# Computing only the chosen experts of each token in seven of eight batches

**Profiler page.** One profiled execution on the slowest core, in us unless ns is written; L12 is line 12 of the kernel. 1 busy time (PEld: TensorE's weight loads), 2 busy tenths in 40 slices (PEclk: granted clock), 3 DMA queues, 4 the chain that ended last, 5 costly groups with the idle time before them and its releaser, 6 DMA issues.

```text
span 508.5 us, 17009 instructions
## 1 busy us (share of the span) xinstructions
PE 447.2 (88%) x7192; PEld 276.3 (54%) x7192; DVE 313.6 (62%) x743; ACT 239.9 (47%) x442; POOL 174.3 (34%) x198
## 2 busy tenths in 40 slices
PE   3567889999799997999799997999899997997697
PEld 2255756566446664566445664566445654565343
DVE  3958297546784496646784396546875397634546
ACT  3435554654437452654436452654426452563350
POOL 3010001640466014640357014550257114630264
PEclk9989999999999998999989998999989998999789
DMA  6592037300922047300822028210732019000001
GB/s 166 190 250 90 6 97 163 99 17 1 228 56 97 15 113 168 98 16 1 220 63 98 15 80 201 77 34 4 192 90 98 15 50 221 15 25 12 1 10 41
DMA packets 37151, 43.66 MB, mean 86 GB/s; under 512 B 4408, under 2 KB 32992, under 8 KB 36576
## 3 DMA queue, kind: packets, MB, share of 16 engines
q1 hardware_dynamic: 36240, 42.68, 31.6%
q10 hardware_dynamic: 848, 0.00, 0.1%
HBM read 11.69 MB, written 4.19 MB: 31 GB/s over the span
## 4 chain that ended last, share of the span: by engine, by line
PE 60%; DVE 15%; DMA 8%; SPq 6%; ACT 5%; issue 3%; POOL 1%; DVEq 0%; POOLq 0%; ACTq 0%
PE ps L478 31%; PE ps L540 7%; DMA q_op<-qs 7%; PE ps L521 7%; PE ps L497 5%; PE ps L549 3%; SPq L297 3%; PE ps L381 3%; DVE st L928 2%; DVE res L1065 2%; SPq L282 2%; DVE mx L950 2%; DVE ks L880 1%; ACT cT L699 1%; DVE y L912 1%
## 5 line engine op out<-in xcount | busy, mean ns | idle before, releaser
L478 PE MATMUL ps<-eT,y2T 128*128 128x512 f16 x768 | 194.3, 394 | 0.8 <-DVE ls L962 0.8
L478 PEld LDWEIGHTS ps<-eT,y2T 128*128 128x128 f16 x768 | 69.9, 100 | 76.7 <-issue 11.1
L734 ACT ACTIVATE e_in<-ps,gs 128x256 f32<-128x256 f32 x184 | 74.7, 469 | 37.0 <-PE ps L478 35.9
L766 ACT ACTIVATE pf<-ps 128x1024 f32<-128x1024 f32 x64 | 65.0, 1019 | 29.9 <-PE ps L521 28.8
L950 DVE TENSOR_REDUCE mx<-ps 128x4 f32<-128x384 f32 x128 | 63.0, 545 | 19.1 <-PE ps L497 19.0
L1191 POOL TENSOR_TENSOR ve<-mv,epst 128x4 f32<-128x4 f32 x16 | 3.2, 202 | 202.4 <-DVE mv L936 161.6
L1028 DVE SCALAR_TENSOR_TENSOR acc<-ps,gs,acc 128x256 f32<-128x256 f32 x72 | 34.8, 484 | 42.7 <-PE ps L478 41.4
L497 PE MATMUL ps<-k_op,q_op 128*32 128x96 f16 x2048 | 36.7, 215 | 17.4 <-DMA q_op<-qs 16.8
L497 PEld LDWEIGHTS ps<-k_op,q_op 128*32 128x32 f16 x2048 | 26.8, 100 | 38.4 <-DMA q_op<-qs 18.9
L540 PE MATMUL ps<-pf,vv 128*32 128x64 f32 x2048 | 42.1, 222 | 3.4 <-DVE att L1010 1.8
L540 PEld LDWEIGHTS ps<-pf,vv 128*32 128x32 f32 x2048 | 31.7, 109 | 20.8 <-ACT pf L766 11.1
(11 more groups left out here) (125 smaller groups left out, 626.8 us busy)
## 6 DMA issues: line engine op xcount, KB each, us to landing
k_op<-ks SPq DMA_DIRECT2D x48, 256.0 KB
q_op<-qs SPq DMA_DIRECT2D x24, 256.0 KB
c_in<-in_ctx SPq DMA_DIRECT2D x8, 512.0 KB, 5.2
x_in<-in_x SPq DMA_DIRECT2D x8, 512.0 KB, 4.3
vv<-vv SPq DMA_DIRECT2D x8, 512.0 KB, 4.6
out<-acc SPq DMA_DIRECT2D x32, 128.0 KB, 2.1
vv<-vv SPq DMA_DIRECT2D x8, 384.0 KB, 6.6
e_in<-in_L_ffn_expert_w SPq DMA_DIRECT2D x1, 2048.0 KB, 12.5
```

Source lines behind the costliest of these rows:

```text
L478: mm = pe.matmul(ps[:, bank, :], y2T[:, a, k, t * P:(t + 1) * P], eT[:, w, k, e * 512:(e + 1) * 512], start=m == 0, stop=m == 5)
L734: a = act.activation(tmp[:, t % 3 % 2, e, q * D:(q + 1) * D], ps[:, expert_bank(j, t, e), q * D:(q + 1) * D], ACT.Copy, scale=gs[:, t, 2 * ...
L766: act.activation(pf[:, u % 3, :], src, ACT.Exp, scale=1.0 / SC).then_inc(s_pf, 1)
```

**Timings so far.**

| what | value |
|---|---|
| median of 3 runs | 511.62 us (508.46 to 515.82) |
| the profiled execution's own time | 510.2 us, span 508.5 us |
| TensorE matmul busy | 447.2 us (88%) |
| of it the expert products | 194.3 us |
| VectorE, ScalarE, GpSimd busy | 313.6, 239.9, 174.3 us |
| moved by DMA | 43.66 MB |
| chain that ended last | TensorE 60%, VectorE 15%, DMA 8%, ScalarE 5% |
| granted TensorE clock, mean | 0.97 |

**Reference program.**

```python
x = x + tanh(g_xattn) * xattn(layernorm(x), ctx, ctx, ...)   # 16 heads, a window of 64 tokens back
y = layernorm(x)
gates = softmax(einsum('bsh,eh->bse', y, gate_w) + gate_b)
top_gates, top_idx = top_k(gates, 2)
expert_out = einsum('bsh,eoh->bseo', y, expert_w) + expert_b          # 8 experts, 256 to 256
selected = take_along_axis(expert_out, top_idx[..., None], axis=2)
x = x + tanh(g_ffn) * (selected * top_gates[..., None]).sum(axis=2)
```

**Modification.** The change leaves the last batch's experts as they were. For the other seven, the gates give each token two experts; TensorE counts the tokens of each expert, VectorE works out the rows (`rows`), and GpSimd scatters each token's normalised row (fp16 high and low parts, 1 KB) twice into a table in HBM sorted by expert, at 128-row tiles of which at most 15 are needed. The tiles are loaded back in four parts, turned by TensorE, copied by ScalarE, multiplied by the weights of their one expert (read at a column offset from a register) and written to HBM; GpSimd gathers two rows per token and VectorE adds them. The tiles are handled in eight pairs: pairs 0 to 4 in the next batch's tail, pairs 5 to 7 in the first pass after it, none in the second pass. The probabilities have two buffers instead of three, and the loops over batches are unrolled on all engines.

```diff
-        pf = sb("pf", [P, 3, 2 * 512])
+        pf = sb("pf", [P, 2, 2 * 512])
...
         @block.sync
+            def reload(j, c):
+
+                q, tiles = NC * j + c, slice(4 * c, min(4 * c + 4, NT))
...
+                sp.wait_ge(n_sc, 16 * 2 * TP * (j + 1))
+                after(sp, s_tt, 2 * (q - 1))
+                sp.dma_start(ysp[:, q % 2, 0:tiles.stop - tiles.start, :], ysc[:, :].rearrange("(p s) d -> p s d", s=NT)[:, tiles, :]).then_inc(n_ys[q % 2], 16)
+
+            def write(j, n):
+
+                u, tiles = NU * j + n, slice(2 * n, min(2 * n + 2, NT))
+                sp.wait_ge(s_re, u + 1)
...
         @block.tensor
+            def slots_turned(j, n):
+
+                u, q = NU * j + n, NC * j + n // 2
...
+                if n % 2 == 0:
+                    pe.wait_ge(n_ys[q % 2], 16 * (q // 2 + 1))
+                after(pe, s_te, u)
+                for s in tiles_of(n):
+                    for m in range(4):
+                        mm = pe.transpose(ps[:, 0, s % 2 * D:(s % 2 + 1) * D].bitcast(F16)[:, m * P:(m + 1) * P],
+                                          ysp[:, q % 2, s % 4, m * P:(m + 1) * P], ident16[:, :])
+                mm.then_inc(s_tt, 1)
+
+            def slots_product(j, n):
+
+                u = NU * j + n
+                if n == 0:
...
+                    pe.wait_ge(s_ei, j + 1)
+                    expert_at[:] = [pe.value_load(eid[0:1, m:m + 1], min_val=0, max_val=(E - 1) * D) for m in range(NT)]
+                pe.wait_ge(s_te, u + 1)
+                after(pe, s_re, u)
+                for s in tiles_of(n):
+                    o = ps[:, 1, s % 2 * D:(s % 2 + 1) * D]
+                    cols = bass.ds(expert_at[s], D)
+                    pe.matmul(o, wsrow[:, :], ebs[:, cols], start=True, stop=False)
+                    for k in range(KC):
+                        for a, w in PASSES:
+                            mm = pe.matmul(o, yspT[:, u % 2, s % 2, (a * KC + k) * P:(a * KC + k + 1) * P], eT[:, w, k, cols],
+                                           start=False, stop=(k, a) == (KC - 1, 1))
+                mm.then_inc(s_mm, 1)
+
+            def slots(j, n):
+
+                if n == 0:
+                    slots_turned(j, 0)
+                if n + 1 < NU:
+                    slots_turned(j, n + 1)
+                slots_product(j, n)
...
+                    if g in (4, 8):
+                        older(4 + g // 4)
                     if g == 11:
-                        expert(0, 3)
                         max_transposes(i, 0)
...
+                        older(7)
...
                 max_transposes(i, 1)
                 second_pass(i, 0)
-                expert(1, 2)
                 second_pass(i, 1)
-                expert(1, 3)
...
                 if more:
-                    expert(3, 2)
                     for k in range(KC):
                         y1_transposes(i + 1, k)
-                else:
-                    expert(3, 0)
+                newer(0)
                 output_projection(i)
...
                 if more:
                     project_k(i + 1)
                     project_q(i + 1)
-                expert(3, 3)
...
+                newer(1)
+                newer(2)
...
         @block.scalar
+            def slots_copied(j, n):
+
+                u, w = NU * j + n, D * (min(2 * n + 2, NT) - 2 * n)
+                act.wait_ge(s_tt, u + 1)
+                after(act, s_mm, u - 1)
+                act.activation(yspT[:, u % 2, :, :].rearrange("p s d -> p (s d)")[:, 0:2 * w], ps[:, 0, 0:w].bitcast(F16), ACT.Copy).then_inc(s_te, 1)
+
+            def slots_result(j, n):
+
+                u, w = NU * j + n, D * (min(2 * n + 2, NT) - 2 * n)
+                act.wait_ge(s_mm, u + 1)
+                after(act, n_ow[u % 3], 16 * (u // 3))
+                act.activation(obuf[:, u % 3, :, :].rearrange("p s d -> p (s d)")[:, 0:w], ps[:, 1, 0:w], ACT.Copy, scale=1.0 / WS).then_inc(s_re, 1)
...
         @block.vector
+                    if i and g == 8:
+                        rows(i - 1)
...
         @block.gpsimd
+            def scatter(j):
+
+                pool.wait_ge(s_ix, j + 1)
+                pool.wait_ge(s_ys, j + 1)
...
+                for n in range(2):
+                    for t in range(TP):
+                        pool.indirect_dma_start(ysc[:, :], bass.IndirectOffsetOnAxis(ap=idx[:, j % 2, TP * n + t:TP * n + t + 1], axis=0),
+                                                y2hl[:, t, :], None).then_inc(n_sc, 16)
...
+            def batch(i):
+                more = i < LAST
                 residual(i)
+                if i >= 1:
+                    scatter(i - 1)
...
+                if i >= 2:
+                    gather(i - 2)
                 pool.wait_ge(s_mv2, i + 1)
                 deviation(i, mv2, 1, rs2, c_ln2, s_rs2)
```

More of the change, by code:

```diff
@@ L311, in max_rows, with store, store_last @@
                     sp.dma_start(q_op[r:r + 1, :, cols], mxT[:, part, cols]).then_inc(n_mr[half], 16)
-            def store(j, t, last=False):
-                if t == 2 or last and t == 3:
-                    sp.wait_ge(s_add, E * (j + 1) + E * (t - 2))
-                else:
-                    sp.wait_ge(s_fin, 3 * j + (3, 4, 0, 5)[t])
-                sp.dma_start(tok(out, j)[:, t, :], acc[:, t, :]).then_inc(n_out, 16)
-            def batch(i, experts, more):
+            def reload(j, c):
+                q, tiles = NC * j + c, slice(4 * c, min(4 * c + 4, NT))
+                if j == 0 and c == 0:
+                    sp.wait_ge(s_wl, NPREP)
+                sp.wait_ge(n_sc, 16 * 2 * TP * (j + 1))
[5 more added lines that the diff above has]
+                if n == 0:
+                    after(sp, n_ga, 16 * 2 * TP * j)
+                sp.dma_start(osc[:, :].rearrange("(p s) d -> p s d", s=NT)[:, tiles, :], obuf[:, u % 3, 0:tiles.stop - tiles.start, :]).then_inc(n_ow[u % 3], 16)
+            def store(j):
+                sp.wait_ge(s_fn, TP * (j + 1))
+                sp.dma_start(tok(out, j), xr[:, j % 4, :, :]).then_inc(n_out, 16)
+            def store_last(t):
+                if t >= 2:
+                    sp.wait_ge(s_add, 1 + E * (t - 1))
+                else:
+                    sp.wait_ge(s_fin, 1 + t)
+                sp.dma_start(tok(out, LAST)[:, t, :], xr[:, LAST % 4, t, :]).then_inc(n_out, 16)
+            def batch(i):
+                more = i < LAST
+                if i >= 2:
+                    write(i - 2, 4)
+                    write(i - 2, 5)
                 max_rows(i, 0)
@@ L344, in _ @@
                 sp.dma_start(eb3[r * E:(r + 1) * E, :], ebp[:, part, :]).then_inc(n_eb3, 16)
[L345 to L348, removed]
+            sp.wait_ge(s_ebl, 1)
+            sp.dma_start(ebd[:, :, :], ebp[:, :, :]).then_inc(n_eb, 16)
+            sp.wait_ge(s_pc, POOL_CONSTS)
+            for c in range(5):
+                sp.dma_start(ysc[:, :].rearrange("(p s) d -> p s d", s=NT)[:, 3 * c:3 * c + 3, :],
+                             obuf[:, :, 0, :].bitcast(F16)).then_inc(n_zs, 16)
+            for i in range(B):
+                if i == 1:
+                    sp.wait_ge(n_eb, 16)
+                    sp.wait_ge(s_wl, NPREP)
+                    sp.dma_start(ebs.rearrange("r (e d) -> r e d", e=E), ebd[:, :, :].rearrange("e r d -> r e d")).then_inc(n_eb, 16)
+                batch(i)
+            for n in range(4, NU):
+                write(LAST - 1, n)
+            store(LAST - 2)
+            store(LAST - 1)
             for t in range(TP):
-                store(B - 1, t, last=True)
-            sp.wait_ge(n_out, 16 * TP * B + 16)
+                store_last(t)
+            sp.wait_ge(n_out, 16 * (LAST + TP))
         @block.tensor
         def _(pe):
+            expert_at = []
             def prep(n):
@@ L481, in expert_product, with count @@
                 mm.then_inc(s_mo, 1)
+            def count(j):
+                pe.wait_ge(s_sel, j + 1)
+                out, total = ps[:, 3, 0:TP * E], ps[:, 3, TP * E:(TP + 1) * E]
+                for t in range(TP):
+                    for n in range(t):
+                        pe.matmul(out[:, t * E:(t + 1) * E], ones[:, :], sel16[:, n, :], start=n == 0, stop=False)
+                    pe.matmul(out[:, t * E:(t + 1) * E], upper[:, :], sel16[:, t, :], start=t == 0, stop=True)
+                for t in range(TP):
+                    mm = pe.matmul(total, ones[:, :], sel16[:, t, :], start=t == 0, stop=t == TP - 1)
+                mm.then_inc(s_cum, 1)
@@ L514, in second_pass @@
                     pe.wait_ge(n_mr[u // TP], 32 * (i + 1))
+                if u == 0:
+                    after(pe, s_ix, i)
                 if u >= 2:
@@ L569, in gate_logits, with batch, older, newer @@
                 mm.then_inc(s_lg, 1)
[L571 to L576, removed]
+            def batch(i):
+                more = i < LAST
+                def older(n):
+                    if i >= 2:
+                        slots(i - 2, n)
```

(185 more changed lines are left out.)

290 lines of the change are left out of this document (168 added, 122 removed).

**Estimate beforehand.** TensorE was taken to bound the two attention passes, with the tail's end hanging on copies, norms and stacking DMAs. Net plus 3.5 to 4 us in seven batches, 28 us, and a few at the end gave 540 us, range 495 to 605.

**Effect.** New time over old: 1.243, so slower.

The changed kernel takes 637.04 us (median of 4 runs, 634.1 to 641.02) against 513.48 us: a ratio of 1.243, 95% interval 1.230 to 1.255. It is 124 us slower.

A forecast was written before the change was run, and what follows sets the result against it.

The forecast's parts named there:

- Fifteen register loads also stand there, with no row to price them: Tail, TensorE: the loads stand where it waits on a 1024-wide ScalarE copy of about 1.0 us; no size given.
- The second pass loses its products: minus 7 us: Second attention pass: without expert products it takes some 16 us, as in batch 0, against 23.3.
- The first pass stays: plus 0.5 us: First attention pass: three tile pairs replace six products, but VectorE gets the row computation between the maxima; plus 0.5 us.
- The tail gains about 10 us: Tail: 70 matmuls 8.1 us, transposes up to 5.4, less two products 2.9; about 10 if 2.7 us idle fills with waits.
- Scattering may arrive late for the tail: Tail: GpSimd scatters start only after the rows are found, may come late and push it further; no size given.
- The sum without the loads, 540 us: Whole kernel: plus 3.5 to 4 us in seven batches, 28 us, and a few at the end for the last gather.
- The strongest way to a faster kernel: transposes cost as little as the second pass's matmuls: 32 in 1.10 us, copies hidden, tail only plus 4.5 us: batches 2 us shorter, about 495 us; faster by over 2%: 0.22.

**Why the prediction was wrong.**

The forecast was 540 us, at most 605; the kernel took 637. The main cause of the slower kernel is the fifteen register loads per batch on TensorE's queue, by which it learns each tile's expert. They stop TensorE for 9.3 us in each of seven batches (66 us of idle time before the first expert matmul), and the matmuls behind the stop run near the lower clock level (0.56 of full speed over 7.5 us in a batch from the middle), which cost another 14 us. Without the loads the kernel took 555.0 us instead of 637.0, against 513.5 before: 82 of the 124 us lost. With the loads kept and no address taken from them it stayed at 635.0; put alone into the old kernel they cost 73 us.

- "Fifteen register loads also stand there, with no row to price them": this is the step that failed. The forecast saw the loads on TensorE's path and then put them into the sum at nothing. They measured 301 + 146 + 18 ns of queue time each, 0.62 us with the gaps. The Trainium skill, "DMA: Bandwidth & Descriptors", section "Latency and other measured facts", gives a floor of about 600 ns for a `tensor_load`. The trace agrees for the whole step from value to value (0.62 us), but not for the load instruction itself, which took 301 ns. Fifteen times that floor would be an estimate of 9 us per batch by that page. Where no row prices a term, the range has to reach up to what an unpriced serial operation on the critical engine may cost; 605 us did not.
- "The second pass loses its products: minus 7 us": right in direction, measured minus 4.5 (18.8 us, it was 23.3). The forecast took 16 us from batch 0; cut like the other windows, to the first transposes at 62.73 us, that pass is 17.1 us long, which gives minus 6. In a batch from the middle there were a granted clock of 0.60 over the first 7.2 us of the pass, behind waits of 0.58 and 1.82 us for VectorE's maxima, and one wait of 1.12 us for the rows of maxima.
- "The first pass stays: plus 0.5 us": measured minus 0.8 (14.3 us, it was 15.1).
- "The tail gains about 10 us": without the loads the tail grew from 19.6 to 30.7 us, 11.1. The size was right, and the terms were near (eight turns in 0.61 us, two tiles' products in 1.85 where 1.62 was forecast). The reason was half of it. The forecast put it all on TensorE's ten tiles, but leaving those out of the kernel without loads brought only 17 us of 555, not 77: a second chain is nearly as long, SyncE's queue, which stacks keys and queries and waits first for the gathers of the batch before. Leaving out the transfers of the sorted rows and the results alone brought 10 us, both together 69 (486.4 us).
- "Scattering may arrive late for the tail": it did not matter. Without the loads the first tile's product followed its turns at once, and of the 12.5 us that TensorE stood before turns, 11.9 were waits for ScalarE's copies and none for a reload. Only with the ten tail tiles out did reloads come late (6.7 us).
- The sum without the loads, 540 us, is near the 555 that the kernel took without them. By the profiles, a batch grew by 5.3 us where 3.5 to 4 were forecast, and the end by 17.0 us where "a few" were: from the last batch's attention output to the end it took 60.6 us, it was 43.6. There TensorE has all fifteen tiles ahead of the last batch's experts (27.5 us, it was 15.7), and the other 5.2 us come behind them.
- "The strongest way to a faster kernel: transposes cost as little as the second pass's matmuls": they cost 0.076 us each (eight in 0.61 us), between the 0.034 of this way and the 0.136 of the sum. It was not enough: the copies did not hide (the 11.9 us above), and the tail grew by 11.1 us without the loads, not 4.5.

**What to carry to other kernels.**

A product that takes its address from the data needs its register filled first, and on the engine that sets the pace this is a serial cost per value: count the values and multiply, before counting columns saved. If the loads can't be avoided, put each next to its use: spread over the pairs, the same fifteen loads cost about 46 us instead of 82. And when work is moved into a stage, list every chain that ends there: with two of nearly equal length, taking one away shows little (here 10 or 17 us, and 69 for both).

**What the runs showed of the hardware that was not expected.**

- Register loads on TensorE's queue are not hidden behind each other: fifteen took 9.3 us. A matmul that uses the register costs nothing measurable more (635.0 us with fixed columns, 637.0 with registers), though the queue has four register operations of 46 ns and one of 32 ns per tile, 0.22 us.
- After the 9.2 us stop the granted clock stood at 0.56 for 7.5 us although TensorE was busy all the time. Without the loads the waits of 1.12 to 1.88 us at the same place were followed by a product and a projection at full speed in five of seven batches (1.85 and 2.78 us); why they were slow in the other two (projection 4.06 us, or product 3.29) was not shown.
- An indirect DMA of 128 rows of 1 KB occupied GpSimd for 0.96 to 1.12 us with 0.30 us to the next, so eight in a row took some 10 us. The 8 KB transfers of the rows of maxima landed in 1.9 us (median) in the kernel before; in the changed kernel one took 5.95 us while the scatters were under way. With the table transfers left out the median was 2.3 us, but the longest still 5.1, so they are not the only cause.
